# Edge keys compared in the front stages, and the scatter of edge counts begun beside the attention gathers

## The diff under test

The edges are loaded by ScalarE's queue in the first stage, the keys are made there, and the comparisons are done in edge_blocks (18), att_weights (6) and gat_rows (15), 39 in all since HALO falls from 48 to 40; gat_rows also makes the places and values. Its loops are written out (straight). gat_sum loses all of that. In it the zeroing of adj goes two tiles a group instead of one, the zeroing of the slots moves from groups 0 to 2 to groups 25 to 27, and GpSimd does 8 scatters after the gathers of each of the last 28 groups, and 40 behind the last. The bounds in COUNTS move: 264 scatters are done by the end of gat_sum, then 56, 96, 16 and 40 in the stages that follow, 336 in moe0, and 24 in layer_rows.

```diff
-HALO = 48
+HALO = 40
-COUNTS = (56, 152, 176, 216, 544)
+COMPARED = (6, 14, 18, 21, 24)
+BESIDE = 224
+COUNTS = (264, 320, 416, 432, 472, 808)
...
@@ edge_blocks @@
         def _(act):
+            for a, name in zip(g.ends, ("src", "dst")):
...
+                act.dma_start(a[0:P - 1, HALO:HALO + SC1], lines(0, P - 1)).then_inc(edges_in, 16)
...
         def _(dve):
+                keys = EdgeKeys(g, keyed)
+                dve.wait_ge(edges_in, 192)
+                keys.made(dve)
+                keys.compared(dve, 0, COMPARED[0])
...
+                if not again:
+                    keys.compared(dve, COMPARED[0], COMPARED[1])
                 dve.wait_ge(located, 1)
...
+                if not again:
+                    keys.compared(dve, COMPARED[1], COMPARED[2])
                 dve.wait_ge(tile_row, 1)
...
@@ gat_rows @@
+        def keep(dve, rows, i):
+            per = -(-(HALO - 1 - COMPARED[4]) // (NG - 1))
+            first = COMPARED[4] + per * i
+            keys.compared(dve, min(first, HALO - 1), min(first + per, HALO - 1))
+            if i == NG - 1:
+                dve.wait_ge(numbered, 1)
+                keys.addressed(dve, spare, again, once)
...
@@ gat_sum, SyncE @@
-                if n < NT:
-                    sp.dma_start(g.adj[n * P:(n + 1) * P, 0:NP].rearrange("p (a c) -> p a c", c=TG),
+                for t in range(2 * n, min(2 * n + 2, NT)):
+                    sp.dma_start(g.adj[t * P:(t + 1) * P, 0:NP].rearrange("p (a c) -> p a c", c=TG),
...
-                if n < 3:
+                if 25 <= n < 28:
...
@@ gat_sum, GpSimd @@
+        FROM, PER = GROUPS - BESIDE // 8, 8
...
+                if n >= FROM:
+                    if n == FROM:
+                        pool.wait_ge(zeroed, 16 * NT)
+                    count_some(g, pool, PER * (n - FROM), PER * (n - FROM + 1))
             groups(pool, body)
+            count_some(g, pool, BESIDE, COUNTS[0])
...
@@ gat_sum, VectorE @@
                 for sl in range(GB):
-                    if sl == 12 and m == 2:
-                        keys()
-                    if 0 < m - 2 < HALO:
-                        if sl == 6:
-                            made.need(made.k)
-                            compared(m - 2)
-                        if sl == 12:
-                            counted(m - 2)
...
@@ EdgeKeys @@
+    def compared(self, dve, first, end):
+        g, same = self.g, self.g.same
+        for k in range(first + 1, end + 1):
+            self.link(dve, dve.tensor_tensor(same[:, :], self.key[:, 0:HALO + SC1], self.key[:, k:HALO + SC1 + k], ALU.is_equal))
+            dve.tensor_tensor(self.ahead, self.ahead, same[:, HALO:HALO + SC1], ALU.add)
+            self.link(dve, dve.tensor_tensor(self.behind, self.behind, same[:, HALO - k:HALO - k + SC1], ALU.add))
...
@@ gat_finish @@
-            count_some(g, pool, 0, COUNTS[0])
+            count_some(g, pool, COUNTS[0], COUNTS[1])
...
@@ layer_rows @@
-            count_some(g, pool, COUNTS[4], SC1)
+            count_some(g, pool, COUNTS[5], SC1)
```

More of the change, by code:

```diff
@@ L117, in _ @@
             dve.memset(g.X[:, NT - 1, :], 0.0)
+            dve.memset(g.ends[0][:, :], PITCH - 1)
             dve.memset(g.ones[:, :], 1.0)
@@ L206, in _ @@
                 return
+            for a, name in zip(g.ends, ("src", "dst")):
+                v = g.inp[name]
+                lines = lambda first, n: v[first:first + n * SC1].rearrange("(p c) -> p c", c=SC1)
+                cells = lambda first, n: v[first:first + n].rearrange("(a c) -> a c", a=1)
+                act.dma_start(a[0:P - 1, HALO:HALO + SC1], lines(0, P - 1)).then_inc(edges_in, 16)
+                act.dma_start(a[P - 1:P, HALO:HALO + TAIL], cells((P - 1) * SC1, TAIL)).then_inc(edges_in, 16)
+                act.dma_start(a[1:P - 1, 0:HALO], lines(SC1 - HALO, P - 2)[:, 0:HALO]).then_inc(edges_in, 16)
+                act.dma_start(a[P - 1:P, 0:HALO], cells((P - 1) * SC1 - HALO, HALO)).then_inc(edges_in, 16)
+                act.dma_start(a[0:P - 2, HALO + SC1:EXT], lines(SC1, P - 2)[:, 0:HALO]).then_inc(edges_in, 16)
+                act.dma_start(a[P - 2:P - 1, HALO + SC1:EXT], cells((P - 1) * SC1, HALO)).then_inc(edges_in, 16)
             x = g.inp["x"]
@@ L484, in __init__ @@
                  finish=None, finisher="act", store=None, links=0, setup_dve=None, keep=None, extra=(),
-                 stores_turned=False, xt=None, width=P, w=None, last=None, only=None, beside=None):
+                 stores_turned=False, xt=None, width=P, w=None, last=None, only=None, beside=None, straight=False):
         nc = g.nc
@@ L501, in __init__, with repeat @@
         nload = len(weights) + (bias is not None) + len(extra)
+        def repeat(engine, body, n):
+            if straight:
+                for i in range(n):
+                    body(i, i == 0)
+            else:
+                each(engine, body, n)
         def where(engine):
@@ L524, in body @@
                             store(sp, u, G * i + u, stored[u])
-                    each(sp, body, NG)
+                    repeat(sp, body, NG)
                     for u in range(G):
@@ L580, in finish_group @@
                         finish(dve, u, G * i + u, i, None, ps[:, u, 0:cols]).then_inc(done if last is None else summed, 1)
-                each(dve, body, NG)
+                repeat(dve, body, NG)
                 if finisher != "act":
@@ L612, in _ @@
                     act.wait_ge(loaded, 16 * nload)
-                each(act, body, NG)
+                repeat(act, body, NG)
         @block.tensor
@@ L637, in body @@
                         ins.then_inc(product, 1)
-                each(pe, body, NG)
+                repeat(pe, body, NG)
 class Store:
@@ L700, in _ @@
             dve.memset(att[:, :, :], 0.0).then_inc(zeroed, 1)
+            keys = EdgeKeys(g, keyed)
+            dve.tensor_tensor(g.bad[0:1, :], g.bad[0:1, :], g.unsorted[:, :], ALU.add).then_inc(bad_ready, 1)
+            keys.compared(dve, COMPARED[2], COMPARED[3])
+            dve.wait_ge(bad_sum, 1)
+            dve.tensor_scalar(g.irregular[:, :], ps[0:1, 6, 0:1], 1.0, None, ALU.min)
+            dve.tensor_scalar(g.limit[:, :], ps[:, 6, 0:1], 1000.0, None, ALU.mult)
             dve.wait_ge(turned, 1)
@@ L710, in _ @@
             ins.then_inc(back1, 1)
+            keys.compared(dve, COMPARED[3], COMPARED[4])
             dve.wait_ge(product1, 1)
@@ L748, in gat_rows, with numbers @@
         out = s.enter_context(g.nc.sbuf_tensor("gr_out", [P, G, WROW], F32))
+        keyed, numbered = sems(g.nc, s, "gr", "keyed numbered")
+        spare, again, once = (s.enter_context(g.nc.sbuf_tensor(f"gr_{n}", [P, SC1], I32)) for n in ("spare", "again", "once"))
+        keys = EdgeKeys(g, keyed)
+        def numbers(pool):
+            pool.iota(spare[:, :], [[1, SC1]], base=NP, channel_multiplier=PITCH).then_inc(numbered, 1)
+        def keep(dve, rows, i):
[5 more added lines that the diff above has]
+                keys.addressed(dve, spare, again, once)
         def setup_dve(dve, w, ready):
@@ L759, in gat_rows @@
         NodeStage(g, "gr", s, KD, D + 2 * HEADS, [(0, KD, g.inp["L0_gnn_W"])], None, ln=1, finish=finish,
-                  setup_dve=setup_dve, store=Store((tiles_of(g.gtable), lambda u: out[:, u, :])))
+                  setup_dve=setup_dve, store=Store((tiles_of(g.gtable), lambda u: out[:, u, :])),
+                  keep=keep, beside=numbers, straight=True)
 def tile_registers(engine, g, name):
@@ L843, in gat_sum @@
         zero = sb("zero", [P, D])
[L844 to L848, removed]
         ps = s.enter_context(nc.psum_tensor("gs_ps", [P, 6, 512], F32))
@@ L878, in body @@
                     sp.wait_ge(zero_ready, 1)
-                if n < NT:
-                    sp.dma_start(g.adj[n * P:(n + 1) * P, 0:NP].rearrange("p (a c) -> p a c", c=TG),
+                for t in range(2 * n, min(2 * n + 2, NT)):
+                    sp.dma_start(g.adj[t * P:(t + 1) * P, 0:NP].rearrange("p (a c) -> p a c", c=TG),
                                  zero[:, :].bitcast(U8)[:, None, 0:TG].broadcast_to([P, NG, TG])).then_inc(zeroed, 16)
-                if n < 3:
+                if 25 <= n < 28:
                     q = BLOCKS0 * B0 // 3
[L884 to L896, removed]
+                    sp.dma_start(g.slots0[(n - 25) * q:(n - 24) * q, :].rearrange("(p t) d -> p t d", p=P),
+                                 zero[:, None, :].broadcast_to([P, q // P, D])).then_inc(slots_zeroed, 16)
             groups(sp, body)
-            sp.wait_ge(zeroed, 16 * (NT + 3))
+            sp.wait_ge(zeroed, 16 * NT)
+            sp.wait_ge(slots_zeroed, 48)
         @block.gpsimd
@@ L1211, in gat_finish @@
         h = sb("h", [P, 2, G, D])
-        numbered, placed, summed = sems(nc, s, "gf", "numbered placed summed")
-        limit = sb("limit", [P, 1])
-        ps = s.enter_context(nc.psum_tensor("gf_ps", [P, 1, 512], F32))
```

(55 more changed lines are left out.)

37 lines of the change are left out of this document (11 added, 26 removed).

## The computation

```python
N, E, D = 6250, 106250, 256
# 1: attention over the edges (4 heads of 64)
h = layernorm(x) @ W
e = leaky_relu(a_src[src] + a_dst[dst], 0.2)
p = exp(e - segment_max(e, dst)[dst])
x = x + relu(segment_sum(p / segment_sum(p, dst)[dst] * h[src], dst) + bias)
# 2: 8 experts, the best two of each node, gelu between two products
x = x + experts0(layernorm(x))
# 3: three layers of mean aggregation; dst and src change roles
g = layernorm(x) @ W_in + b_in
for l in range(3):
    agg = segment_sum(g[src], dst, N) / max(degree, 1)
    g = relu(agg @ W_agg[l] + g @ W_self[l] + b_hid[l])
x = x + g @ W_out + b_out
# 4: 8 experts, the best one of each node, with a capacity
x = x + experts1(layernorm(x))
```

## Baseline

| | before |
|---|---|
| median of 3 runs | 6651.16 us |
| profiled execution, its own time | 6640.8 us |
| its span in the profile | 6639.2 us |
| PE busy | 4368.5 us (66%) |
| VectorE (DVE) busy | 2771.9 us (42%) |
| ScalarE (ACT) busy | 1993.6 us (30%) |
| GpSimd (POOL) busy | 2297.2 us (35%) |
| scatters into adj, 832 of mean 1025 ns | 852.7 us |
| the two additions after a comparison, L1056 and L1057 | 586 and 589 ns |

### One profiled run, no edit

One profiled execution on the slowest core, in us unless ns is written; L12 is line 12 of the kernel. 1 busy time (PEld: TensorE's weight loads), 2 busy tenths in 40 slices (PEclk: granted clock), 3 DMA queues, 4 the chain that ended last, 5 costly groups with the idle time before them and its releaser, 6 DMA issues. The chain is left out here.

```text
span 6639.2 us, 70000 instructions
## 1 busy us (share of the span) xinstructions
PE 4368.5 (66%) x18152; PEld 3180.4 (48%) x18152; DVE 2771.9 (42%) x7322; ACT 1993.6 (30%) x5006; POOL 2297.2 (35%) x2356
## 2 busy tenths in 40 slices
PE   5377667777403041189421499999999999648992
PEld 3244444444303030178310177777777788535561
DVE  2488888887835010011121377772333233340013
ACT  1244444444302010033100066663333333211112
POOL 0366666666472757700477400010001000020004
PEclk8655665555655555599755699999999999859996
DMA  2633343333200220056410033335334433212112
GB/s 87 195 110 110 111 110 111 109 111 85 65 6 5 73 76 19 19 181 213 138 35 9 25 98 100 101 115 160 101 103 125 144 97 96 75 37 78 65 57 84
DMA packets 618026, 603.74 MB, mean 91 GB/s; under 512 B 151544, under 2 KB 541081, under 8 KB 617651
## 3 DMA queue, kind: packets, MB, share of 16 engines
q1 hardware_dynamic: 501064, 333.49, 16.8%
q0 software_dynamic: 110320, 259.57, 13.3%
q10 hardware_dynamic: 6268, 6.40, 0.3%
HBM read 428.62 MB, written 171.37 MB: 90 GB/s over the span
## 5 line engine op out<-in xcount | busy, mean ns | idle before, releaser
L1932 PE MATMUL gl_ps<-hp,gl_wide 128*128 128x512 f32 x7203 | 1736.8, 399 | 21.8 <-ACT gl_wide L1991 14.4
L1932 PEld LDWEIGHTS gl_ps<-hp,gl_wide 128*128 128x128 f32 x7203 | 1347.2, 189 | 354.0 <-issue 54.4
L1024 PE MATMUL gs_ps<-gs_rows,gs_ohf 128*128 128x260 f32 x1760 | 910.9, 646 | 389.1 <-DVE gs_rows L1177 287.7
L911 POOL DMA_INDIRECT gs_rows<-gtable,gs_idx x880 | 930.2, 1057 | 590.5 <-issue 304.9
L1292 POOL DMA_INDIRECT adj<-value,place x832 | 852.7, 1025 | 446.7 <-issue 268.6
L1991 ACT CAST gl_wide<-gl_adj 128x512 fp32r<-128x512 uint8 (+2 forms) x1274 | 758.9, 597 | 796.5 <-PE gl_ps L1932 711.3
L1024 PEld LDWEIGHTS gs_ps<-gs_rows,gs_ohf 128*128 128x128 f32 x1760 | 461.0, 304 | 512.0 <-issue 451.7
L1991 DVE CAST gl_wide<-gl_adj 128x512 fp32r<-128x512 uint8 (+2 forms) x637 | 262.1, 412 | 722.1 <-PE gl_ps L1932 665.4
L961 ACT ACTIVATE gs_rows<-gs_rows 128x64 f32<-128x64 f32 x1760 | 491.7, 342 | 0.0
L1894 POOL DMA_DIRECT2D parts<-gl_parts x98 | 57.0, 582 | 1224.1 <-DVE gl_parts L2071 1213.5
L2037 DVE TENSOR_TENSOR gl_cs<-gl_cs,gl_adj 128x512 f32<-128x512 f32 (+2 forms) x624 | 411.9, 660 | 61.2 <-DMA gl_adj<-adj 5.5
(11 more groups left out here) (379 smaller groups left out, 5232.5 us busy)
## 6 DMA issues: line engine op xcount, KB each, us to landing
gl_adj<-adj SPq DMA_DIRECT2D x1617, 64.0 KB, 1.9
m_w<-in_L_ffn_W SPq DMA_DIRECT2D x114, 512.0 KB
adj<-gs_zero SPq DMA_DIRECT2D x49, 784.0 KB
parts<-gl_parts POOLq DMA_DIRECT2D x98, 384.0 KB, 3.0
hp<-parts POOLq DMA_DIRECT2D x14, 1792.0 KB, 9.8
gl_own<-parts POOLq DMA_DIRECT2D x147, 128.0 KB, 3.5
n_w<-in_L_ffn_w SPq DMA_DIRECT2D x16, 1024.0 KB
slots<-gs_zero SPq DMA_DIRECT2D x3, 4864.0 KB
```

Source lines behind the costliest of these rows:

```text
L911: pool.indirect_dma_start(rows[:, z, k, :], None, g.gtable, bass.IndirectOffsetOnAxis(idx[:, z, k:k + 1], 0)).then_inc(landed[z], 16)
L1024: nc.tensor.matmul(ps[:, sl % U, 0:D + HEADS], ohf[:, (sl // U) % 2, sl % U, :], slot_row(z, sl)[:, 0:D + HEADS], start=True, stop=True).t ...
L1932: ins = nc.tensor.matmul(ps[:, bank(n, u), :], wide[:, (NT * n + j) % WR, u * P:(u + 1) * P], hp[:, j, :], start=j == 0, stop=j == NT - 1)
```

## A guess before measuring

GpSimd was to bound the last 28 attention groups at about 31.6 us each. The terms, -255 + 129 + 10 - 35 - 25 + 25 + 10 - 5 = -146 us, gave 6500 us, range 6420 to 6630.

## Timing with the edit

Change in run time: +1.0%.

| | before | after |
|---|---|---|
| median | 6650.26 us (8 runs) | 6720.30 us (7 runs) |
| ratio, 95% interval | | 1.0105, 1.009 to 1.0119 |
| span in the profile | 6639.2 us | 6708.8 us |

The kernel is 1.05% slower, 70 us. The page's busy times hardly differ, and its queues show one change: the load queue of ScalarE (q10) now also carries the edges.

The account below looks back on a forecast made before the run.

Parts of the forecast that it names:

- GpSimd becomes the bound at 31.6 us a group: Attention pass, last 28 groups: eight scatters add 10.7 us to 21 us of gathers; 28 x 4.6 = 129 us lost.
- The 40 scatters behind the last gather, 10 us: End of the attention pass: the 40 scatters left after the last gather add about 10 us.
- Comparing less gives 35 us: Attention pass, groups before the scatters: VectorE, nearly the bound, loses 2.2 us of comparing per group, gaining some 35 us.
- The flags come sooner, 25 us: Attention pass start: zeroing of slots no longer precedes the first flags, which were waited for 33 us; 25 us back.
- The front costs 25 us since the keys fall into waits: Stages before the attention pass: keys and 24 comparisons fall mostly into waits, fifteen go into a half-busy stage; 25 us altogether.
- The stage with the last 288 scatters, layer_rows, gains 255 us: Layer-one rows: scatters set the time; with 24 left the stage takes some 215 us instead of 471, a gain of 255.
- The small terms: Eight more scatters in the expert stage cost 10 us; keys gone from the attention finish give 5 us back.
- The rival: Attention pass: SyncE's five flag loads crawl beside scatters, 38 to 45 us a group, kernel near 6750; slower by over 0.2%: 0.14.

## Afterwards

### Why the prediction failed

**The main cause.** The kernel got 70 us slower because the attention pass took 345.5 us more, 1921.9 in place of 1576.4, which eats the 326 us that layer_rows gained. With eight scatters behind each group's 16 gathers, GpSimd issues up to 20 indirect DMAs without a break; from some 6 to 9 us into such a run until some 3 us behind it, many register instructions of VectorE take 0.70 us in place of 0.06 (15.4% of them in these groups, 0.4% before), and it isn't VectorE alone: between 1080 and 1500 us 12 of 258 register instructions of TensorE took about 0.70 us where none of 360 had, and ScalarE idled 124.8 us for no named reason ahead of one line (1110 to 1800 us, 1.8 before). A group took 39.0 us in place of 27.3, and the 28 groups with scatters 339 us more together; the end of the pass took 32 more, its first three groups 24 less. Gathers of four bytes a partition in the same place cost the same (39.1 us a group, 6717 us); compute instructions (iota) that kept GpSimd away even longer, 12.2 us, left a group at 34.1 us and the kernel at 6575 us; and with pauses put among the scatters, 7.0 us more work a group, the kernel took 6685 us in place of 6720.

**GpSimd becomes the bound at 31.6 us a group: wrong, the step that failed.** The forecast added times, 16 x 1.30 for the gathers and 10.7 us for the scatters, and took all other engines as unharmed: 129 us lost over 28 groups. They lost 339 us. GpSimd was never the bound with the scatters in: it still waited for products, some 9 us a group. Even four scatters a group, which leave it at 26 us of work, raised the group from 27.0 to 31.3 us when they stood apart and to 33.5 us in one block.

**The 40 scatters behind the last gather, 10 us: undersized.** From the last group's scan of flags to the next stage's first load it is 78 us in place of 46, 32 more. An unbroken run of DMAs, the last 40 scatters at its end, stands beside the last groups' work.

**Comparing less gives 35 us: wrong.** VectorE lost 2.2 us of work a group, and groups 2 to 21 went from 27.3 to 26.8 us, but groups 22 to 24 took 29 to 30, so that by the scan of group 26 the gain was 1 us. With no scatter at all beside the gathers the way from the first scan to the last took 1482.9 us in place of 1479.2. VectorE was busy for 21 of 27 us, and the forecast called it nearly the bound. That a long comparison covers the register instructions behind it, so that taking it out frees little, is only argued.

**The flags come sooner, 25 us: right.** The first scan comes 23 us behind the first gather in place of 51. The second follows after 46.5 us in place of 31.8, the third after 21.7 in place of 33.4, and there the pass is 24 us ahead.

**The front costs 25 us since the keys fall into waits: wrong, and half of what it cost.** It cost 52 us. The timeline of the kernel after, 0 to 75 us (SPq and ACTq are DMA queues), and from the DMA view the rate over 16 to 46 us in 40 slices:

```profile
14.75 1.49 ACTq L215 DMA_DIRECT2D ends<-in_dst  x1
16.27 15.75 ACTq L216 DMA_DIRECT2D ends<-in_dst  x1
...
33.86 1.36 ACTq L220 DMA_DIRECT2D ends<-in_dst  x1
...
35.70 26.56 ACTq L223 DMA_DIRECT2D X<-in_x  x1
49.18 0.06 DVE L1286 MEMSET place<- 128x1 f32 x1 [43.77 <-DMA ends<-in_dst]
...
71.34 0.58 DVE L1303 TENSOR_TENSOR ends<-ends,same 128x832 bf16<-128x832 bf16 x1
71.97 0.16 DVE L246 COPY eb_tiles_i<-eb_dst 119x7 int32<-119x7 int32 x1
```

```profile
GB/s 26 26 26 26 26 26 26 24 25 26 26 25 19 25 26 26 26 25 26 26 29 24 42 34 48 30 68 97 167 223 228 225 215 257 307 317 334 338 340 331
```

The edges are there only at 49 us. Their 128 lines are loaded as 127 (L215) and one (L216), once for the sources and once for the targets, and the two loads of 127, 413 KB each, crawl one behind the other at 26 GB/s: the 254 packets of a line each run from 5.2 to 46.6 us in the trace. The issue of the one line is held up for 15.75 us behind the second. Then keys and six comparisons take 22.8 us before VectorE looks at the stage's own input, which was ready at 31.6 us before the change. Nothing falls into a wait: the stage's first own instruction moves from 31.6 to 72.0 us. The Trainium skill, "DMA: Bandwidth & Descriptors", section "Why a DMA increments its semaphore by 16 and not by 1", says that a DMA is split over the largest number of DMA engines up to 16 that divides the slowest dimension of both sides that is longer than one, and that 127 partitions go to one. The trace agrees with 26 GB/s here against 340 GB/s for the 128 lines of x in the same stage. In gat_rows, the stage before the attention pass, 15 comparisons and the making of the places, 39 us of VectorE work, cost 13 us.

**The stage with the last 288 scatters, layer_rows, gains 255 us: right in kind, undersized.** It gained 326. The pace behind the scatters, 78 matmuls in 55 us, was taken as the stage's own, which gave 215 us in the end; with 24 scatters it makes its 294 in 123 us. The stage as it was before was counted as 471 us and took 449.9: its window began 13 us ahead of it, and the last term, 31 us, was 23. And the first 25 of those 55 us weren't free yet: the last scatter stood at 3744.2 us, and VectorE's additions came 10 to 11 us apart until 3763 and once more 7.7 us apart, before they followed one another in 0.6 to 1.4 us within a group of tiles.

**The small terms: right.** Eight more scatters in the expert stage were to cost 10 us, and it took 12.0 more; the end of attention without the keys was to give 5 back and gave 5.1. The stages between them, with 8 scatters fewer, took 14.0 less, which the forecast had at nothing.

**The rival was near by luck, for another reason.** It said that SyncE's loads of the flags would crawl as its stores in layer_rows did, three in 22.7 us, that a group would take 38 to 45 us and the kernel 6750. The group's time was hit, but each load of flags was issued in 0.42 us, the same median as before, and the scan that reads them idled for 82 us in the whole pass, where it had idled for 59. Nor had the stores crawled: each was issued in 0.32 us, and they came 11.2 us apart because VectorE's additions before them did, with their products and the earlier stores long done. That was the sign of slowed engines beside scatters, in the trace of before, and it was read as a fault of SyncE's stores.

**What stays open.** Why the other engines slow is not shown. It isn't the writing, since byte gathers did the same, but the length of a run alone isn't it either. In groups 28 to 53 twelve gathers of rows in a row, 15 us, slowed VectorE in none of 14 cases in the kernel with the compute instructions and in none of 7 in the one with the pauses; twelve DMAs of which four were scatters did in 13 of 13; sixteen gathers in a row did in all 25. So the small DMAs count for more than the gathers of rows, and no experiment separates their number from the length of the run. In layer_rows before the change, 288 scatters and nothing else, two additions of VectorE stood 11.2 us apart, and the slowing lasted 26 us behind the last scatter; the 0.70 us of the attention pass don't explain that. With eight scatters in twos "issue" was less than half and the slowed time 9.9 us a group in place of 18.0, yet a group took 37.6 us. And four scatters one by one cost 4 us a group with 3.3 us of slowed time. Some of the cost may go another way, perhaps through the three-group ring in which each gather waits for a product three groups back; this was only argued.

### What to carry to other kernels

An engine that has idle time is not free to take DMAs: a stream of indirect DMAs on GpSimd without a break slowed VectorE's sequencing, and TensorE's and ScalarE's starts with it. Put such DMAs one by one between others, or break them into blocks of four with real pauses, which cost less here (6653 and 6685 us, against 6697 and 6720 in one block), though no placement beside the gathers beat the kernel before. Read "issue" ahead of a frequent line beside the length and the kind of GpSimd's runs. A row of a timeline that joins several instructions tells how far apart they stood and not how long each took. A load of 127 partitions is worth another cut (26 GB/s here), and a wait can only cover work whose inputs have come before it begins.

### What was not expected of the hardware

Register instructions of VectorE went from 57 to 698 ns in the middle of a run of indirect DMAs, while its work on data kept its 424 ns. It came with 8 scatters and with 8 byte gathers alike, 5.7 to 9.5 us into the run, and in the attention pass mostly ended within some 3 us behind it; a pause of 0.7 us between runs didn't end it, and after pauses of 2.1 to 2.7 us it had mostly ended: in the kernel with pauses it filled 3.3 us of the 18 us in which pauses and scatters stood, much of that left over from the gathers before. Twelve gathers of rows in a row, 15 us, didn't bring it on in any of 21 cases, and four gathers, four scatters and four gathers did in all 13. Behind 288 scatters in a row it lasted 26 us more.
